# A DLRM tower with a three-layer cross network: layer 1's feature pairs in another order, shifted rows loaded from a DRAM copy

### Which function is being tuned?

```
B, F, D, M = 512, 39, 16, 128
e = stack([tbl_f[ids[:, f]] for f in range(F)], axis=1)        # 512 x 39 x 16
x0 = xk = e
for W in (f0, f1, f2):                                         # f0: 39*39 x 128, f1, f2: 128*39 x 128
    z = einsum('bfd,bgd->bfgd', x0, xk).reshape(b, f * g, d)
    xk = einsum('bpd,pm->bmd', z, W)
    outs.append(xk)
z = sum(concatenate(outs, axis=1), axis=-1)                    # 512 x 384
h = concatenate([z, dense_ctx], axis=1)
h = maximum(h @ W_top1 + b_top1, 0)
h = maximum(h @ W_top2 + b_top2, 0)
y = h @ W_top3
```

### Which lines change?

The pairs are laid out with k = 7 j + t instead of 3 t + j: partition 3 f + j of tile t holds the pair (f, f + 7 j + t). All 7 tiles have 117 rows, and the pairs with k = 20 have zero weights. `tripled` is repeated innermost, so that `turned` has three equal rows for each feature. `shift` first writes one row for each feature, and then the first 20 again, to DRAM (59 rows of 2 KB, two transfers, two buffers in turn), waits for it, and then loads the tiles 0 and 1, 2 and 3, and 4 to 6 in three transfers, in which the row of one partition is an unbroken run of 4, 4 and 6 KB. Group 0 goes the same way as the others; before, its tiles 0 and 1 were copied from SBUF and its tiles 2 to 6 came from a DRAM copy. `keep_turned` waits for the DRAM store in place of the multiplications.

```diff
@@ -46,7 +46,9 @@
 NK = F // 2 + 1
 KPT = P // F
 KT = -(-NK // KPT)
-ROWS = [F * min(KPT, NK - KPT * t) for t in range(KT)]
+R1 = KPT * F
+LAPS = F + KPT * KT - 1
+PARTS = [(0, 2), (2, 4), (4, KT)]
...
 def pair_rows():
 
-    k = np.arange(NK)[:, None]
-    f = np.arange(F)[None, :]
+    f, j, t = (x.reshape(-1) for x in np.meshgrid(np.arange(F), np.arange(KPT), np.arange(KT), indexing="ij"))
+    k = KT * j + t
     g = (f + k) % F
-    return (f * F + g).reshape(-1), (g * F + f).reshape(-1)
+    return f * F + g, g * F + f, k
...
-        tripled = sb("tripled", [P, TPG, KPT, F])
-        turned = sb("turned", [KPT * F, COLS])
-        shifted = sb("shifted", [KPT * F, KT, COLS])
+        tripled = sb("tripled", [P, TPG, F, KPT])
+        turned = sb("turned", [R1, COLS])
+        shifted = sb("shifted", [R1, KT, COLS])
...
-        turned_dram = nc.dram_tensor("turned_dram", [F + NK - 1, COLS], F32, kind="Internal").ap()
+        turned_dram = nc.dram_tensor("turned_dram", [2, LAPS, COLS], F32, kind="Internal").ap()
...
-        shifted_in = [sem(f"shifted_in{t}") for t in range(KT)]
+        shifted_in = [sem(f"shifted_in{h}") for h in range(len(PARTS))]
...
-            def shift(G):
+            def shift(G, par):
 
                 sp.wait_ge(turned_ok, G + 1)
-                for t in range(KT):
-                    sp.wait_ge(pairs_ok, KT * (G - 1) + t + 1)
+                laps = turned_dram[par]
+                one = turned[0:R1:KPT, :]
+                sp.dma_start(laps[0:F, :], one).then_inc(turned_stored, 16)
+                sp.dma_start(laps[F:LAPS, :], turned[0:KPT * (LAPS - F):KPT, :]).then_inc(turned_stored, 16)
+                sp.wait_ge(turned_stored, 32 * (G + 1))
+                for h, (t0, t1) in enumerate(PARTS):
+                    if not (isinstance(G, int) and G == 0):
+                        sp.wait_ge(pairs_ok, KT * (G - 1) + t1)
                     if isinstance(G, int) and G == 1:
-                        sp.wait_ge(l1_done, t + 1)
-                    for j in range(ROWS[t] // F):
-                        k = KPT * t + j
-                        sp.dma_start(shifted[j * F:(j + 1) * F, t, :],
-                                     turned[k:k + F, :]).then_inc(shifted_in[t], 16)
+                        sp.wait_ge(l1_done, t1)
+                    rows = bass.AP(tensor=laps.tensor, offset=laps.offset + t0 * COLS,
+                                   ap=[[COLS, F], [KT * COLS, KPT], [1, (t1 - t0) * COLS]])
+                    sp.dma_start(shifted[:, t0:t1, :].rearrange("p t n -> p (t n)"), rows).then_inc(shifted_in[h], 16)
...
-                        shift(4 * c + gi + 2)
-
-
-            sp.wait_ge(turned_ok, 1)
-            for t in range(DIRECT):
-                for j in range(KPT):
-                    k = KPT * t + j
-                    sp.dma_start(shifted[j * F:(j + 1) * F, t, :], turned[k:k + F, :]).then_inc(shifted_in[t], 16)
-                if t == 0:
-                    sp.dma_start(turned_dram, turned[0:F + NK - 1, :]).then_inc(turned_stored, 16)
-            sp.wait_ge(turned_stored, 16)
-            for t in range(DIRECT, KT):
-                rows = turned_dram[KPT * t:KPT * t + F, :]
-                overlapping = bass.AP(tensor=rows.tensor, offset=rows.offset,
-                                      ap=[[COLS, ROWS[t] // F], [COLS, F], [1, COLS]])
-                sp.dma_start(shifted[0:ROWS[t], t, :], overlapping).then_inc(shifted_in[t], 16)
-
-            shift(1)
+                        shift(4 * c + gi + 2, gi % 2)
+
+
+            shift(0, 0)
+            shift(1, 1)
...
-                              ap=[list(base.ap[0]), list(base.ap[1]), [0, KPT], list(base.ap[2])])
+                              ap=[list(base.ap[0]), list(base.ap[1]), list(base.ap[2]), [0, KPT]])
                 nc.scalar.copy(tripled[:], rep).then_inc(tripled_ok, 1)
 
             def keep_turned(G):
 
                 act.wait_ge(turned_ps, G + 1)
                 if not (isinstance(G, int) and G == 0):
-                    act.wait_ge(pairs_ok, KT * G)
-                nc.scalar.copy(turned[:], turn_ps[0:KPT * F, :]).then_inc(turned_ok, 1)
+                    act.wait_ge(turned_stored, 32 * G)
+                nc.scalar.copy(turned[:], turn_ps[0:R1, :]).then_inc(turned_ok, 1)
...
-                dve.wait_ge(shifted_in[t], 16 * (ROWS[t] // F) * G + 16 * (KPT if t < DIRECT else 1))
-                r = ROWS[t]
-                nc.vector.tensor_tensor(to[0:r, :], turn_ps[0:r, :], shifted[0:r, t, :],
+                h = [t < t1 for _, t1 in PARTS].index(True)
+                dve.wait_ge(shifted_in[h], 16 * (G + 1))
+                nc.vector.tensor_tensor(to[0:R1, :], turn_ps[0:R1, :], shifted[:, t, :],
                                         ALU.mult).then_inc(pairs_ok, 1)
...
-                    last = nc.tensor.transpose(turn_ps[0:KPT * F, k * P:(k + 1) * P],
-                                               tripled[:, k].rearrange("p k f -> p (k f)"), ident[:])
+                    last = nc.tensor.transpose(turn_ps[0:R1, k * P:(k + 1) * P],
+                                               tripled[:, k].rearrange("p f j -> p (f j)"), ident[:])
...
-                nc.tensor.matmul(l1_ps[:], w0_s[0:ROWS[t], t * M:(t + 1) * M], shifted[0:ROWS[t], t, :],
+                nc.tensor.matmul(l1_ps[:], w0_s[:, t * M:(t + 1) * M], shifted[:, t, :],
...
-    w0 = np.zeros((2, KT * KPT * F, M), f0.dtype)
-    w0[0, :a.size] = f0[a]
-    w0[1, F:b.size] = f0[b[F:]]
-    w0 = np.ascontiguousarray(w0.reshape(2, KT, KPT * F, M).transpose(0, 2, 1, 3)).reshape(2, KPT * F, KT * M)
+    a, b, k = pair_rows()
+    w0 = np.zeros((2, R1 * KT, M), f0.dtype)
+    w0[0, k < NK] = f0[a[k < NK]]
+    w0[1, (0 < k) & (k < NK)] = f0[b[(0 < k) & (k < NK)]]
+    w0 = w0.reshape(2, R1, KT * M)
```

More of the change, by code:

```diff
@@ L76 @@
 W1_CUT = 20 * M
-DIRECT = 2
 SMALL_K = {1000: 8, 1250: 16}
@@ L173, in build @@
         raw = scaled[:].rearrange("p s n -> p (s n)")
-        w0_a, w0_b, w0_s = (raw[0:ROWS[0], n * KT * M:(n + 1) * KT * M] for n in range(3))
+        w0_a, w0_b, w0_s = (raw[0:R1, n * KT * M:(n + 1) * KT * M] for n in range(3))
         spare = {8: x2q[:].rearrange("p q m -> p (q m)"), 16: shifted[:].rearrange("p t n -> p (t n)")}
@@ L441, in _ @@
             act.wait_ge(w0_sum, 1)
-            nc.scalar.copy(w0h[0:ROWS[0], :], w0_s).then_inc(w0h_ok, 1)
+            nc.scalar.copy(w0h[0:R1, :], w0_s).then_inc(w0h_ok, 1)
             nc.scalar.copy(w1h[:, W1_CUT:], w1_raw[:, W1_CUT:]).then_inc(w1h_ok, 1)
@@ L464, in keep_pair_hi @@
                 act.wait_ge(l1_done, n - 1)
-                r = ROWS[t]
-                nc.scalar.copy(ph[0:r, slot, :], bank[0:r, :]).then_inc(pair_hi, 1)
+                nc.scalar.copy(ph[0:R1, slot, :], bank[0:R1, :]).then_inc(pair_hi, 1)
             def keep_x1_hi(G, par, early):
@@ L640, in keep_pair_lo @@
                 dve.wait_ge(pair_hi, n + 1 - KT)
-                r = ROWS[t]
-                nc.vector.tensor_tensor(pl[0:r, slot, :], bank[0:r, :], ph[0:r, slot, :].bitcast(F32),
+                nc.vector.tensor_tensor(pl[0:R1, slot, :], bank[0:R1, :], ph[0:R1, slot, :].bitcast(F32),
                                         ALU.subtract).then_inc(pair_lo, 1)
@@ L724, in _ @@
             dve.wait_ge(w0h_ok, 1)
-            nc.vector.tensor_tensor(w0l[0:ROWS[0], :], w0_s, w0h[0:ROWS[0], :].bitcast(F32),
+            nc.vector.tensor_tensor(w0l[0:R1, :], w0_s, w0h[0:R1, :].bitcast(F32),
                                     ALU.subtract).then_inc(w0l_ok, 1)
@@ L807, in contract_pairs @@
                 pe.wait_ge(pair_lo, n + 1 - KT)
-                r = ROWS[t]
+                r = R1
                 w = slice(t * M, (t + 1) * M)
@@ L994 @@
     f0 = np.asarray(inputs["L0_rec_f0"])
-    a, b = pair_rows()
-    w0 = np.zeros((2, KT * KPT * F, M), f0.dtype)
-    w0[0, :a.size] = f0[a]
-    w0[1, F:b.size] = f0[b[F:]]
-    w0 = np.ascontiguousarray(w0.reshape(2, KT, KPT * F, M).transpose(0, 2, 1, 3)).reshape(2, KPT * F, KT * M)
+    a, b, k = pair_rows()
[3 more added lines that the diff above has]
+    w0 = w0.reshape(2, R1, KT * M)
     arrays = {"ids": np.ascontiguousarray(inputs["ids"])}
```

### What did one profiled run look like?

How to read it: one execution, slowest core, us unless ns; L and a number is a source line. 1 busy time by engine, 2 the same in 40 slices (tenths; PEclk the granted TensorE clock), 3 DMA queues, 4 the chain that set the end, 5 groups by cost and what they waited for, 6 DMA issues and landing times.

```text
span 786.7 us, 13057 instructions
## 1 busy us (share of the span) xinstructions
PE 680.7 (87%) x3061; PEld 535.0 (68%) x3061; DVE 555.9 (71%) x1549; ACT 488.6 (62%) x1531; POOL 537.9 (68%) x527
## 2 busy tenths in 40 slices
PE   1053699999999999997999999996999999999957
PEld 1051178777777777885877777885877778887736
DVE  1055279999999768784879677894889677886700
ACT  0016068787877886765567886664677876675540
POOL 6205749999767999996566979997666556666700
PEclk9995589999999999998999999998999999999969
DMA  3501227315322131224213131223203020331010
GB/s 97 146 21 34 64 83 210 107 41 91 76 44 83 31 85 35 61 52 66 73 21 87 17 85 34 77 44 65 71 26 85 20 93 2 89 48 24 14 20 1
DMA packets 46463, 47.65 MB, mean 61 GB/s; under 512 B 16941, under 2 KB 28062, under 8 KB 46305
## 3 DMA queue, kind: packets, MB, share of 16 engines
q1 hardware_dynamic: 42064, 45.66, 22.8%
q0 software_dynamic: 4320, 1.11, 2.0%
HBM read 16.67 MB, written 5.63 MB: 28 GB/s over the span
## 4 chain that ended last, share of the span: by engine, by line
PE 57%; DMA 14%; DVE 8%; POOL 8%; issue 7%; ACT 5%; SPq 2%; DVEq 0%; POOLq 0%; ACTq 0%
PE l_ps L829 13%; PE l_ps L830 12%; PE l_ps L831 12%; DMA shifted<-in_small 5%; PE l_ps L840 4%; DVE xd L673 4%; PE l_ps L846 3%; POOL e_next L361 3%; POOL scaled L387 3%; ACT scaled L484 2%; DMA x2q<-x_dram 2%; PE l_ps L810 2%; PE l_ps L811 2%; PE l_ps L812 2%; DMA shifted<-turned_dram 2%
## 5 line engine op out<-in xcount | busy, mean ns | idle before, releaser
L484 ACT ACTIVATE scaled<-l_ps,ep 128x128 f32<-128x128 f32 x1280 | 348.9, 384 | 137.8 <-PE l_ps L831 131.0
L673 DVE SCALAR_TENSOR_TENSOR xd<-l_ps,e_cur,xd 128x128 f32<-128x128 f32 x1152 | 331.1, 343 | 92.5 <-PE l_ps L831 85.9
L387 POOL TENSOR_TENSOR scaled<-scaled 128x512 f32<-128x512 f32 x192 | 246.9, 1309 | 113.4 <-ACT scaled L484 112.3
L829 PE MATMUL l_ps<-w1h,x1h 128*128 128x512 f32 (+1 forms) x640 | 279.7, 437 | 9.5 <-DVE xd L673 6.9
L830 PE MATMUL l_ps<-w1l,x1h 128*128 128x512 f32 (+1 forms) x640 | 252.4, 394 | 0.0
L831 PE MATMUL l_ps<-w1h,x1l 128*128 128x512 f32 (+1 forms) x640 | 252.0, 394 | 0.0
L361 POOL DMA_INDIRECT e_next<-in_tbl,idx_cur x135 | 131.6, 975 | 36.8 <-issue 25.4
L829 PEld LDWEIGHTS l_ps<-w1h,x1h 128*128 128x128 f32 x640 | 122.9, 192 | 46.4 <-DVE xd L673 18.6
L831 PEld LDWEIGHTS l_ps<-w1h,x1l 128*128 128x128 f32 x640 | 122.4, 191 | 26.4
L830 PEld LDWEIGHTS l_ps<-w1l,x1h 128*128 128x128 f32 x640 | 123.0, 192 | 20.3
L389 POOL TENSOR_TENSOR scaled<-scaled 128x512 f32<-128x512 f32 x63 | 80.6, 1303 | 20.9 <-ACT scaled L484 20.5
(11 more groups left out here) (80 smaller groups left out, 446.8 us busy)
## 6 DMA issues: line engine op xcount, KB each, us to landing
shifted<-turned SPq DMA_DIRECT2D x306, 78.0 KB
x2q<-x_dram SPq DMA_DIRECT2D x64, 64.0 KB
x_dram<-xd SPq DMA_DIRECT2D x15, 256.0 KB, 2.4
e_next<-in_tbl,idx_cur POOLq DMA_INDIRECT x135
e_dram<-ep SPq DMA_DIRECT2D x4, 320.0 KB
eblk<-e_dram SPq DMA_DIRECT2D x32, 40.0 KB
shifted<-turned_dram SPq DMA_DIRECT2D x4, 234.0 KB
shifted<-in_small SPq DMA_DIRECT2D x1, 790.0 KB
```

Source lines behind the costliest of these rows:

```text
L387: nc.gpsimd.tensor_tensor(s[step + 1], s[step], s[step + 1], ALU.add).then_inc(pool_added, 1)
L484: last = nc.scalar.activation(scaled[:, 2 * ja + tt, i * M:(i + 1) * M], l2_ps[:, 2 + tt, i * M:(i + 1) * M], ACT.Copy, scale=ep[:, TPG * ...
L673: nc.vector.scalar_tensor_tensor(out=acc, in0=y, scalar=e_col, in1=acc, op0=ALU.mult, op1=ALU.add).then_inc(fma_done, 1)
L829: nc.tensor.matmul(y, xh, w1h[:, rows], start=True, stop=False)
```

### How fast was the old version?

| quantity | before |
|---|---|
| median of the runs | 785.91 us |
| lowest and highest of the runs | 785.6 and 787.1 us |
| the profiled execution, its span | 786.7 us |
| TensorE (PE) busy | 680.7 us (87%) |
| VectorE (DVE) busy | 555.9 us (71%) |
| ScalarE (ACT) busy | 488.6 us (62%) |
| GpSimd (POOL) busy | 537.9 us (68%) |
| moved by the dynamic hardware DMA queue | 45.66 MB in 42,064 packets |
| `shifted<-turned` transfers | 306, of 78.0 KB each |
| `shifted<-turned_dram` transfers | 5 |
| layer 2 starts (first matmul of line 829) | 100.0 us |

### What happened to the run time?

The edit cost 0.71% of the run time.

| quantity | before | after |
|---|---|---|
| median of 13 runs each | 785.91 us | 791.61 us |
| lowest and highest | 781.75 and 789.09 us | 788.68 and 795.98 us |
| the profiled execution, its span | 786.7 us | 788.2 us |
| `shifted` tiles written by | 5 loads and 306 copies | 48 loads |
| moved by the dynamic hardware DMA queue | 45.66 MB in 42,064 packets | 48.74 MB in 33,084 packets |

The ratio is 1.0071, with a 95% interval of 1.0053 to 1.0089: the kernel became 0.7% slower.

What follows compares the result with a forecast made beforehand. The start was taken as bound by its transfers, then TensorE's contraction; elsewhere no multiplication waited for transfers. From 786 us, minus 6 (loads) and 2.5 (clock), plus 1.5 (group 1) and 1.5 (late tiles), gives 780.5 us, range 774 to 788.

Steps and rivals of the forecast that it cites:

- loads that spread wider: Start, group 0's turn to layer 2: features outermost spread the same bytes wider, ending the contraction near 92.5 instead of 98.5, 6 us off.
- a clock that rises sooner: Start, contraction: if TensorE runs unbroken, its clock of 0.50 may rise earlier, for 2 to 4 us more; 2.5 in the sum.
- each block of 39 rows goes at a pace of its own: Old tile loads in the start: each 39-row block seems to move at about 24 GB/s, with few running at a time.
- The first group after the start: Group 1: its store and load start only after its own turn; VectorE probably waits 1 to 2 us, 1.5 in the sum.
- the first tile may come half a microsecond late in a group: Other 14 groups: first tile possibly half a microsecond late, charged 0.1 us per group, 1.5 us in all.
- The new round trip: Other 14 groups, SyncE's first issue to first tile: about 2.8 us, 0.8 us issue, some 3 us for 479 KB: 6.6 us.
- the 6.0 us that VectorE was said to leave for it: Before the change, from SyncE's first issue to the first multiplication (237.32 to 243.31), 6.0 us pass.
- the slack that should have taken most of it: Other 14 groups: VectorE has some slack against TensorE, so a late first tile is charged only 0.1 us per group.
- The one way named for a slower kernel: DRAM round trip of 8 us or more: each of 14 groups loses over 1 us, time about 793 us; slower given 0.19.
- The 12 us per group of SyncE's issue time: SyncE's queue: 12 us of issue time saved per group, taken to be off the path.

### Why was the prediction wrong?

- **The start was forecast to gain 8.5 us, in two terms: 6 us from loads that spread wider, and 2 to 4 us (2.5 in the sum) from a clock that rises sooner. It gained 14.1 us; the mechanism was right, the loads' term was right in size, and the clock's was too small.** Layer 2 started at 85.9 us instead of 100.0 us. The contraction of the first group began at 76.6 us, and at its old pace of 2.09 us per tile would have ended at 91.2 us instead of 98.5 us.

  Of these 7.3 us, 1.3 lie ahead of the transfers: the group's features were turned by 67.9 us instead of 69.2 us. In the other kernels that were run this came at 68.7 to 69.6 us, whichever way the pairs were laid out, so nothing shows it to come from the change. The other 6.0 us come from the transfers. In the kernel before, a load of 234 KB brought a tile every 3.2 us, and the last one, of 156 KB, took 3.0 us; the changed loads of 468 KB, with the 39 features outermost, were in 4.0 to 4.9 us after issue. By the times of its packets, the old loads kept 3.1 DMA engines busy (80 to 92 us) and the last one 2.0 (93 to 95 us), the new ones 13.0 (74 to 78 us, after). The Trainium skill, "DMA: Bandwidth & Descriptors", in "Why a DMA increments its semaphore by 16 and not by 1", says that the number of DMA engines of a transfer is the largest up to 16 that divides the outermost sizes of both sides. By that rule the old loads had 3 engines (2 in the last) and the new ones 13, and the trace agrees. The forecast had it that each block of 39 rows goes at a pace of its own. That is not so: in a kernel before whose first group alone was loaded in transfers of 39 rows each, with the 39 outermost, they kept 13.2 engines busy.

  The contraction was counted at its old pace, 14.6 us in all, and took 7.8 us, a gain of 6.8 us where 2.5 had been put down: with the tiles close together TensorE was busy for 7.78 us out of 7.8 and was granted 0.80 of its clock, ten of the 14 matmuls taking 0.59 us at the full 2.4 GHz, whereas before, with gaps between tiles, it stayed at 0.50 (1.2 GHz). In three other kernels with the tiles close together the contraction took 8.8, 9.2 and 9.4 us.
- **The first group after the start was expected to cost 1 to 2 us.** VectorE waited 4.0 us for its tile, and from the end of the first group's layer 1 to the end of this one's 36.0 us passed instead of 33.1 us. The loss is larger than that difference, as the kernel before ran the first 6 us of its layer 2 at half clock (0.50, 100 to 106 us): with only the first group loaded the faster way in the kernel before, the same stretch took 31.2 us.
- **The step that failed: "the first tile may come half a microsecond late in a group ... I charge 0.1 us per group, 1.5 us in all". The first chunk alone lost 18.8 us.** The new round trip was forecast at 6.6 us and took 7.2 us, which is near. But the 6.0 us that VectorE was said to leave for it were read at a chunk's border, where VectorE first copies the new chunk's embeddings (1.3 us). Inside the first chunk VectorE came for its tile 4.5 us after SyncE's first issue. So the tile was 2.7 us late, not 0.6. And the slack that should have taken most of it was not there: in the first chunk TensorE and VectorE had been busy 98% and 93% of the time (99.2 to 235.0 us, before), and VectorE's wait (2.4 to 4.0 us in each group, 11.8 in all) passed on to TensorE. Over the chunk TensorE was idle 13.9 us longer than before and, at a lower clock, busy 4.9 us longer. After each of these waits the granted clock fell to 0.50 for a part of the next 6 us: 2.5 us idle were followed by 6 us at 0.72. One of TensorE's idle times, 2.2 us, was not the tile's: an addition of VectorE's beside GpSimd's took 2.77 us instead of 1.32 us.
- **The one way named for a slower kernel was a round trip of 8 us or more, with all 14 groups paying and 793 us.** A round trip of 7.2 us was enough. The time came near that figure (791.6 us) by luck: four groups paid and the other eleven did not: their stretches were 2.6 us shorter in the trace.
- **The 12 us per group of SyncE's issue time were taken to be off the path.** That holds: with 3 loads in place of 20 copies per group, but without the wait for the store, the kernel took 774.2 us, no better than the old 20 copies behind a faster load of the first group (772.5 us).

The main cause, shown from both sides: each group's shifted rows now have to be stored to DRAM, the store has to land, and only then can they be loaded. With the loads ahead of the store (layer 1 then gets another group's rows, and the bytes are the same) the changed kernel took 774.2 us instead of 791.6 us. With nothing but such a store and its wait added to the kernel before, that kernel took 818.0 us instead of 785.5 us. And with only the first group loaded the faster way, and the others as before, the kernel before took 772.5 us, so the start's gain of some 13 us is real and is eaten by this wait. The landing of the small store took 2.0 us in the start and in the first chunk; in some later groups up to 3.2 us passed from its issue to the first load's. The Trainium skill, "DMA: Bandwidth & Descriptors", in "Anatomy of one DMA", puts the fixed cost of one DMA on GpSimd's path at about 2.0 us, most of it the receipt of the write. The stores here, issued by SyncE, agree with it in the start and in the first chunk, and took longer in some later groups.

Open: why the eleven later groups took up 20.7 us of such waits without loss after the change, and lost 9.7 us to 22.9 us of them when only the store and its wait were added to the old copies. Three things are known. In most later groups VectorE came for its tile 5.3 to 6.3 us after SyncE's first issue in the kernel before, not 4.5 us, so there was more room. After the change, ScalarE waited 3.4 us for the gathers of the next chunks instead of 13.4 us, so a part of VectorE's waits only stood in the place of that one. And TensorE was busy for 441.3 us in these eleven groups after the change, for 443.2 us before, and for 447.3 us with the store added to the old copies; its idle time was 25.0, 25.7 and 31.3 us. Whether that is all was not tried. The 4.2 us by which the medians differ more than the profiled executions were not traced either.

### What carries over to other kernels?

Read the slack for a hand-over in the stage that has least of it, from the producer's first issue to the consumer's start, and not at one convenient place: here it was 4.5 us inside the first chunk, 6.0 us at the chunk's border where it was read, and 5.3 to 6.3 us in most groups behind it. A copy kept in SBUF costs one landing, a detour through DRAM costs two in a row (2.9 us more here), which fewer and larger transfers do not give back where issue time was free. Where one part of a change helps one stage and harms another, the two can be had apart: the faster load of the first group alone, with the old copies behind it, was 1.7% faster than before.

### What did the runs show of the hardware?

- The order of the dimensions of a load set how many DMA engines it used, and so its pace: 117 rows of 2 KB with a block index of 3 outermost came every 3.2 us (3.1 engines busy with them, 75 GB/s), and the last load, of 78 rows with an index of 2, took 3.0 us (2.0 engines, 49 GB/s). With 39 rows outermost 13.0 engines were busy and 323 GB/s came in after the change; with the same outermost 39 in rows of 2 KB, in the kernel before, 13.2 engines and 198 GB/s. The mean busy share of the 16 engines and the GB/s, gathers included, stand at the end of these rows, before:

```profile
80.00:92.00 12.00, 7.99 (x8) 2.01 (x8) 2.58 (x4) 0.00 (x0) 9.22 (x10) 0.50 0.30 82
93.00:95.00 2.00, 1.60 (x2) 0.50 (x2) 0.35 (x1) 0.00 (x0) 1.41 (x2) 0.50 0.19 56
```

After:

```profile
74.00:78.00 4.00, 1.38 (x2) 0.83 (x3) 2.22 (x4) 0.01 (x1) 3.09 (x4) 0.50 0.91 328
```

- TensorE busy 58% of the time in contractions with gaps of mostly 1.0 to 1.3 us (one of 4.2 us) was granted half the clock for the whole 24 us (74 to 98 us, before):

```profile
74.00:98.00 24.00, 13.98 (x14) 3.84 (x15) 4.35 (x7) 1.35 (x1) 17.73 (x19) 0.50 0.26 68
```

The same contractions without gaps (after):

```profile
76.60:84.40 7.80, 7.78 (x16) 3.54 (x17) 3.63 (x6) 0.00 (x0) 5.82 (x7) 0.80 0.30 82
```

- VectorE's addition of two SBUF tiles of 128x512 took 0.68 us where no addition of GpSimd's ran beside it, and 2.77 us (after the change) and 3.14 us (with the loads ahead of the store) where two of them did.
